# Pre-LN graph attention on one core: the order of the side units and of two kinds of transfers in the sync queue

## The diff under test

In groups 1, 2 and 3 the unit `("q", 0)` stands ahead of `("vT", 1)` and `("v", 1)` instead of behind them; `("rT", 0)` and `("rB", 0)` move with it. In group 3 the units `hT` now come four in a row (0 to 3, then 4 to 7 behind k's first half), `rB` 1 comes behind `hT` 7, and v's first half behind k's second. In group 3 the sync queue no longer issues the 16 transfers of `("q", 1)` when the unit ends, but at tick 15, behind the loads of x that follow `hT` 0 to 3. The normalisation of x tiles 4 to 7 starts at ticks 14, 17, 20, 25 of group 3 instead of 15, 19, 23, 29.

```
@@ plan()
     orders[1] = [(("q", 1), 0), (("rT", 1), 9), (("rB", 1), 13), (("k", 0), 0), (("vT", 0), 0), (("v", 0), 0),
-                 (("k", 1), 0), (("vT", 1), 0), (("v", 1), 0), (("q", 0), 41), (("rT", 0), 52), (("rB", 0), 55)]
+                 (("k", 1), 0), (("rT", 0), 42), (("q", 0), 44), (("rB", 0), 0), (("vT", 1), 0), (("v", 1), 0)]
     orders[2] = orders[1]
-    orders[3] = [(("q", 1), 0), (("hT", 0), 0), (("hT", 1), 0), (("rT", 1), 0), (("hT", 2), 0), (("hT", 3), 0),
-                 (("rB", 1), 0), (("k", 0), 0), (("hT", 4), 0), (("hT", 5), 0), (("vT", 0), 0), (("hT", 6), 0),
-                 (("hT", 7), 0), (("v", 0), 0), (("k", 1), 0), (("vT", 1), 0), (("v", 1), 0), (("q", 0), 41),
-                 (("rT", 0), 0), (("rB", 0), 0)]
+    orders[3] = [(("q", 1), 0), (("hT", 0), 0), (("hT", 1), 0), (("hT", 2), 0), (("hT", 3), 0), (("rT", 1), 0),
+                 (("k", 0), 0), (("hT", 4), 0), (("hT", 5), 0), (("hT", 6), 0), (("hT", 7), 0), (("rB", 1), 0),
+                 (("k", 1), 0), (("vT", 0), 0), (("v", 0), 0), (("rT", 0), 0), (("q", 0), 0), (("rB", 0), 0),
+                 (("vT", 1), 0), (("v", 1), 0)]
@@
 NORM_AT = [tuple(2 * SLOTS + 17 + 8 * t + n for n in (0, 1, 3)) for t in range(4)] + [
-    tuple((G - 1) * SLOTS + (15, 19, 23, 29)[t - 4] + n for n in (0, 1, 3)) for t in range(4, T)]
+    tuple((G - 1) * SLOTS + (14, 17, 20, 25)[t - 4] + n for n in (0, 1, 3)) for t in range(4, T)]
+Q_STACK_TICK = 15
@@ sync engine, body()
                             stack_k((gu + 1) % 2, u[1], raw_parted, part_index(b, gu, u) + 1)
+                        if u == ("q", 1) and gu == G - 1:
+                            continue
                         if u[0] == "q":
                             stack_q(u[1], raw_parted, part_index(b, gu, u) + 1,
@@
                             load_x(b + 1, u[1] + 4, False)
+                    if g == G - 1 and group_tick == Q_STACK_TICK:
+                        stack_q(1, raw_parted, part_index(b, g, ("q", 1)) + 1, b * STEPS + g * T * J)
                     if g == G - 1 and not last and group_tick % 8 == 7:
```

## What the kernel has to compute

```
B, N, D, H = 8, 1024, 512, 16          # hd = 32
h = relu(layernorm(x))                  # no affine part
q, k, v = split_heads(h @ Wq.T), split_heads(h @ Wk.T), split_heads(h @ Wv.T)
a = einsum('bhnd,bhmd->bhnm', q, k) * D**-0.5 + 2 * adj[:, None]
a = where(any(a != 0, -1), a, -inf);  p = softmax(a, -1);  p = where(isnan(p), 0, p)
o = einsum('bhnm,bhmd->bhnd', p, v)  -> (B, N, D)
return x + o @ Wo.T                     # all float32
```

## Baseline

| what | value |
|---|---|
| time, median of 3 runs | 3030.2 us (3026.79 to 3031.14) |
| the profiled execution | time 3028.92 us, span 3027.1 us |
| TensorE busy | 2879.9 us, 95% |
| VectorE / ScalarE / GpSimd busy | 1990.9 us (66%) / 2096.4 us (69%) / 392.4 us (13%) |
| granted TensorE clock, mean | 0.986 of full speed |
| ScalarE `activation` of one 128x512 `side` unit | 0.60 us |
| GpSimd low part of one `hT` unit, mean | 1.284 us |
| chain that ended last | TensorE 80%, sync queue 5%, "issue" 5%, transfers 3%, ScalarE 3% |

### Profiler output for the unedited kernel

How to read it: one execution, slowest core, us unless ns; L and a number is a source line. 1 busy time by engine, 2 the same in 40 slices (tenths; PEclk the granted TensorE clock), 3 DMA queues, 4 the chain that set the end, 5 groups by cost and what they waited for, 6 DMA issues and landing times.

```text
span 3027.1 us, 84191 instructions
## 1 busy us (share of the span) xinstructions
PE 2879.9 (95%) x30272; PEld 2294.2 (76%) x30272; DVE 1990.9 (66%) x3601; ACT 2096.4 (69%) x3716; POOL 392.4 (13%) x492
## 2 busy tenths in 40 slices
PE   6999999999999989999899999999999999999998
PEld 4788777787678877787777877778777787777875
DVE  5677656676567765677656766566765676656774
ACT  4778766777567775677656776577765777757784
POOL 1001300112000120011200112001220012200000
PEclk8999999999999999999999999999999999999999
DMA  7432342223423243223432234322343223332321
GB/s 240 120 82 75 107 129 80 77 71 115 115 80 78 71 131 105 73 74 78 127 109 70 71 86 121 105 74 68 97 117 98 75 74 96 114 97 57 78 64 43
DMA packets 235491, 283.30 MB, mean 94 GB/s; under 512 B 38544, under 2 KB 133904, under 8 KB 234288
## 3 DMA queue, kind: packets, MB, share of 16 engines
q1 hardware_dynamic: 235056, 277.63, 32.9%
HBM read 120.19 MB, written 23.07 MB: 47 GB/s over the span
## 4 chain that ended last, share of the span: by engine, by line
PE 80%; SPq 5%; issue 5%; DMA 3%; ACT 3%; POOL 2%; DVE 1%; ACTq 0%; POOLq 0%; DVEq 0%
PE blockT L526 24%; PE side L496 17%; PE scores L561 15%; PE o_acc L536 14%; PE side L512 6%; SPq L360 5%; DMA q_stack<-part_lo 2%; ACT probs L683 1%; POOL part_lo L933 1%; PE scores L512 1%; PE side L507 1%; DMA xbuf<-in_x 1%; POOL part_hi L931 1%; PE side L500 1%; ACT probsT L647 0%
## 5 line engine op out<-in xcount | busy, mean ns | idle before, releaser
L841 DVE CUSTOM_DVE_ANT_0 scores<-scores,adj_sb 128x1024 f32<-128x1024 f32 x1024 | 1258.6, 1229 | 774.3 <-PE scores L561 771.7
L683 ACT ACTIVATE probs<-scores,neg_max 128x1024 f32<-128x1024 f32 x1024 | 1144.8, 1118 | 223.7 <-DVE neg_max L841 170.3
L526 PE MATMUL blockT<-ident,probs 128*128 128x128 f32 x8192 | 1206.9, 275 | 9.0 <-DVE probsT L851 5.3
L526 PEld LDWEIGHTS blockT<-ident,probs 128*128 128x128 f32 x8192 | 989.9, 141 | 283.9 <-issue 50.3
L647 ACT ACTIVATE probsT<-blockT 128x512 f32<-128x512 f32 x1280 | 762.7, 599 | 578.3 <-PE blockT L526 552.5
L561 PE MATMUL scores<-k_stack,q_stack 128*128 128x512 f32 x2048 | 741.1, 443 | 68.0 <-DMA q_stack<-part_lo 38.2
L496 PE MATMUL side<-hT_hi,w_part 128*128 128x512 f32 x1488 | 635.9, 437 | 25.7 <-DVE oT L748 20.2
L851 DVE COPY probsT<-blockT 128x512 f32<-128x512 f32 x768 | 527.2, 686 | 134.7 <-PE blockT L526 128.5
L536 PE MATMUL o_acc<-probsT,v_sb 128*32 128x128 f32 x16384 | 505.6, 276 | 0.0
L561 PEld LDWEIGHTS scores<-k_stack,q_stack 128*128 128x128 f32 x2048 | 331.0, 190 | 194.1 <-issue 119.2
L536 PEld LDWEIGHTS o_acc<-probsT,v_sb 128*32 128x32 f32 x16384 | 436.0, 111 | 44.5 <-issue 43.7
(11 more groups left out here) (64 smaller groups left out, 867.7 us busy)
## 6 DMA issues: line engine op xcount, KB each, us to landing
xbuf<-in_x SPq DMA_DIRECT2D x128, 256.0 KB, 3.7
adj_sb<-in_adj SPq DMA_DIRECT2D x64, 512.0 KB, 4.2
k_stack<-part_hi SPq DMA_DIRECT2D x504, 64.0 KB, 2.0
k_stack<-part_lo SPq DMA_DIRECT2D x504, 64.0 KB, 2.0
q_stack<-part_hi SPq DMA_DIRECT2D x504, 64.0 KB, 2.0
q_stack<-part_lo SPq DMA_DIRECT2D x504, 64.0 KB, 2.0
out<-xbuf SPq DMA_DIRECT2D x64, 256.0 KB, 2.2
w_part<-wk_split SPq DMA_DIRECT2D x31, 512.0 KB, 4.5
```

What stands on the lines that cost most here:

```text
L526: last = nc.tensor.transpose(blockT[:, mi % 2, j * P:(j + 1) * P], probs[:, t % 2, j, mi * P:(mi + 1) * P], ident[:, :])
L683: nc.scalar.activation(probs[:, t % 2, j, :], scores[:, s % 2, :], ACT.Exp, bias=neg_max[:, g % 2, t * J + j:t * J + j + 1], scale=-1.0, a ...
L841: nc.vector.tensor_tensor_reduce(out=scores[:, s % 2, :], in0=scores[:, s % 2, :], in1=adj_sb[:, t, :], scale=-2.0, scalar=BIG, op0=ALU.ad ...
```

## Timing with the edit

Change in run time: -1.5%.

The changed kernel takes 2985.1 us (median of 4 runs, 2981.7 to 2987.7) against 3030.2 us before (median of 3; a fourth execution, of 3454.5 us, is left out as slow): a ratio of 0.9853 with a 95% interval of 0.9834 to 0.9873, that is 45 us less.

The account below looks back on a forecast made before the run. TensorE was taken to set the time, so only its waits and slow clock could be won. Gains of 43, 7 and 18 us against 22 us of new stops: 3030 - 68 + 22 = 2984 us, range 2962 to 3010.

Parts of the forecast that it names:

- Batch ends: At 7 batch ends, q ready earlier removes TensorE's stops for q_stack and the slow clock behind: 4.4 + 1.8 us each, 43 us.
- Short stops of q elsewhere: TensorE's short stops for q_stack at the other groups go as q is ready earlier: 7 us won.
- Loads of x: Early in group 3, x loads ahead of 16 stacking transfers remove most of TensorE's 20.2 us stops for late oT: 18 us.
- New stops: In group 3, more hT neighbours, hT 7's normalisation and GpSimd held by late q transfers cost 3 us per batch, 22 us.
- The strongest way to the other side: Late q transfers and four-in-a-row hT each stop TensorE 4-5 us per batch, slowing the clock: 3040 us; slower: chance 0.05.

## Afterwards

### Why the prediction was right in its sum and wrong in its terms

The forecast was 2984 us, within 2962 to 3010, and faster; measured were 2985.1 us. That the sum came out so closely is luck: the gain at the batch ends was put 31 us too high, and the other gains together about 29 us too low.

**The main cause of the 45 us** is that two waits of TensorE have gone, each shown by doing its part of the change alone. With the loads of x issued ahead of q's sixteen transfers, and nothing else changed, the kernel took 3003 us, 22 to 39 us less, and the stops for the late oT (20.2 us in 7 batches) were gone, and with them the slow clock that followed six of them. With q's first half ahead of v's second half, and nothing else changed, it took 3010 us, 15 to 28 us less, and the 38.2 us of waits for q_stack were gone. Both together took 2976 us, 56 us less. The rest of the change, hT in runs of four and the earlier normalisation, then lost 9 us of it.

**Batch ends, 43 us forecast: the failed step.** The forecast gave every batch end its whole stop of 4.4 us back and the 1.8 us of slow clock behind it, as if q's transfers alone held TensorE. At five of the seven ends the engines jump back to the start of the loop over the middle batches, and that ends almost as late: the changed kernel still stops there for 3.2 to 3.8 us, in all 16.8 us where the same five stops were 21.7 us before, and the granted clock still falls to 0.50 to 0.60 for the next 4 us. Only the ends of batch 0 and batch 6, with no jump, gave their stops back (1.8 and 3.4 us), and the one of batch 6 the slow clock too (0.50 over the 4 us behind it before, 1.00 after, at twice the speed some 2 us). That makes about 12 us. With the middle batches written out instead of looped, the changed kernel has no such stop and the clock stays at 1.00, so it was the jump. The trace of before had it in plain sight: one of the seven batch ends carried the label "issue" (a wait for which the profile finds no releaser) and not q_stack, with 3.7 us.

**Short stops of q elsewhere, 7 us forecast:** 16.8 us of the 38.2 us lay there, at the start of groups 2 and 3, and all went. Seven batch ends at 4.4 us leave only 7 us of the 38.2 us for the rest; in the trace five ends stood under this label, with 21 us together.

**Loads of x, 18 us forecast:** the mechanism was right, and the size was too small. The 20.2 us of waits went, and so did the slow clock behind them, which the forecast counted at the batch ends and left out here: behind six of the seven stops the granted clock stood at 0.57 to 0.65 for 4 us, about 10 us in all by an estimate from these shares. Together that is 30 us, and this part alone gained 22 to 39 us. The one batch whose rows the forecast used is the one in which the clock stayed at 1.00.

**New stops, 22 us forecast:** the mechanisms and the size were right. The wait for `raw` doubled, 10.3 us more, as six neighbours of hT replaced four, and hT 7 waits 1.5 us in each of 7 batches for its normalisation, 10.4 us: 20.7 us. In the batch that was read GpSimd is held for 4.6 us by q's late transfers, which costs ScalarE 2.3 and TensorE 1.7 us. Another 6 us came in small waits, and 7 us of other small waits for the `side` bank went, for which the forecast had no term. Against the kernel with both moves and the old order of hT the net price is only 9 us, because there q follows k's second half so closely that it waits 9.6 us for its weights, and the new order spares that wait.

Put together, the rows give some 66 us won (12 at the batch ends, 17 in q's short stops, 30 at oT, 7 in small waits) and 27 us lost, so 39 us of the 42 us by which the two profiled executions differ.

**The strongest way to the other side,** 3040 us by two new stops of 4 to 5 us per batch with the clock falling behind each, did not come: the new stops are at most 1.9 us each, and the granted clock did not fall behind any of them.

**Still open:** the same 45 us are 32 us when the batches are written out (2966 to 2934 us), since there q_stack costs only 12.3 us even in the old order. Why the loop makes q's transfers later by more than the jump was not isolated. One contribution is visible: from the end of ScalarE's copy into `raw` to the start of GpSimd's `part_hi` it is 0.54 us in the loop of the changed kernel and 0.07 us in the written-out kernel. And of the 51.5 us that the changed kernel gains by being written out, the jumps explain some 27 us; the rest lies in the middle batches away from the jumps, in part as shorter waits for `raw` (10.2 us less), and was not isolated further.

### What to carry to other kernels

When a wait is about to be removed, list each place where it stands, one by one, and ask at each what would end next to last; a single place that carries another label, "issue" at one of seven batch ends, can name the next limit. Read the clock behind every stop, too, and in more than one batch: here one batch of seven showed none of the 10 us. A queue that issues one after another makes a late load out of sixteen small transfers that nobody needs yet, and the victim can be two engines away (x, VectorE, oT, TensorE); moving them back is worth it as long as the buffers they hold are not wanted meanwhile. And a reordering in several parts is worth measuring part by part: here one part cost 9 us that the total did not show, and a sum that fits can hide terms that are 31 us off.

### What the runs showed of the hardware that was not expected

- A jump back in this loop stops TensorE for 3.2 to 3.8 us, in the case read with a DMA share of 0.42 and ScalarE busy for 2.1 us of it, and the granted clock is 0.50 to 0.60 for the 4 us behind it. The Trainium skill, "Advanced Engine Details and Errata", section "Control Flow Timing", gives about 51 ns for a branch that is always taken and about 108 ns for compare-and-branch; the stop in the trace is over sixty times the first and some thirty times the second, so the branch instruction is not what it costs. The same page, section "ISA Cache", gives an engine 32 KB for instructions (128 KB on TensorE), only two cache lines, and 256 instructions to a line of 16 KB; by these figures the 128 KB would hold 2048 instructions, an estimate. A middle batch has 3784 matmuls and as many weight loads on TensorE. By this a jump back to the start of a batch finds its target no longer kept; no run here shows whether that is the cause.
- The hand-over from ScalarE's copy into `raw` to GpSimd takes 0.55 us in the loop (median of 93 in the changed kernel) and 0.06 us where the batches are written out (median of 95); in batch 0 of the same looped kernel, which stands outside the loop, it is 0.06 us too. Two things differ: in the loop a wait compares with a register, and `wait_apart` puts a semaphore increment behind it. Which of them costs the time was not separated. In the loop of the changed kernel, then written out (timeline: start, us, instruction, idle before):

```profile
1154.77 0.60 ACT L644 ACTIVATE raw<-side 128x512 f32<-128x512 f32 x1 [0.72 <-PE side L505]
...
1155.91 0.61 POOL L940 CAST part_hi<-raw 128x512 fp32r<-128x512 f32 x1 [18.95 <-ACT raw L644]
```

```profile
1160.65 0.60 ACT L644 ACTIVATE raw<-side 128x512 f32<-128x512 f32 x1
...
1161.32 0.61 POOL L940 CAST part_hi<-raw 128x512 fp32r<-128x512 f32 x1 [25.39 <-ACT raw L644]
```

- The length of a stop alone did not tell whether the clock falls. At oT in the kernel before, 4 us at 0.62 followed a stop of 2.6 us and 4 us at 1.00 one of 2.8 us. At the jumps of the kernel with both moves one stop of 3.1 us was followed by 0.50 and two others of 3.1 us by 1.00. The stops of up to 1.9 us at hT in the changed kernel left it at 1.00, while one of 1.9 us at a batch's end of the written-out kernel before was followed by 4 us at 0.57. Behind all batch-end stops of 3.4 us and more in the kernels before and after it stood at 0.50 to 0.62.
